# A two-graph GNN layer pair: the second graph's first aggregates as three products of halves

### What does this kernel compute?

```python
# layer 0: x0 is the input, 512 nodes x 256 features per graph
Ah = A + eye
dh = rsqrt(sum(Ah, axis=-1))
out = relu(einsum('bnm,bmf,fc->bnc', dh[:, :, None] * Ah * dh[:, None, :], x, kernel) + bias)
x1 = layernorm(x + out)
# layer 1: attention over the same A, three powers of the transition matrix
e = leaky_relu(sj[:, None, :] + si[:, :, None] + ab, 0.2)
T = A * exp(e); T = T / (sum(T, -1) + 1e-12)
H = sum over k < 3 of (T^k x1) @ Wk[k] + bk[k]
y = layernorm(x1 + relu(H))
```

### What does the change do?

For the second graph, `aggregate1` makes each of the 16 products of the first layer's aggregates as three single-pass products of halves. The adjacency's high halves are copied by ScalarE (`high_adj`) and their rests made by DVE (`low_adj`); the diagonal's halves are made by ScalarE (`high_diag`) and GpSimd (`low_diag`); the scaled product is written by ScalarE as a high half, and DVE makes the rest (`low_xkd`). The second graph's block sums move from DVE to GpSimd, ahead of its `add_loop`, and the first graph's roots of degrees are taken as one and three columns, not two and two. The first graph keeps its float32 aggregates.

```diff
-        s_hi, s_lo = m_hi, m_lo
+        ah_hi, ah_lo, s_hi, s_lo = m_hi[1], m_lo[1], m_hi, m_lo
...
-        v1_hi, v1_lo = r_hi, r_lo
+        xkd_hi, xkd_lo, v1_hi, v1_lo = r_hi[1], r_lo[1], r_hi, r_lo
...
-        xkd = [u10[g][:, :, 0, :] for g in range(GRAPHS)]
+        xkd = u10[0][:, :, 0, :]
...
+        diag_hi, diag_lo = blocks(v2_lo[1], 0), blocks(v2_lo[1], 2)
...
-                    pe.wait_ge(*((deg1_done[1], NB), (r0_done[0], 3), (r0_done[0], 2), (xkd_done[1], 1))[i])
+                    pe.wait_ge(*((deg1_done[1], NB), (r0_done[0], 3), (r0_done[0], 2), (xkd_lo_done, 1))[i])
...
-            def aggregate(g, i):
-
-                pe.wait_ge(loop_added[g], i + 1)
+            def aggregate0(i):
+
+                pe.wait_ge(loop_added[0], i + 1)
                 for j in range(NB):
                     if i == 0:
-                        pe.wait_ge(xkd_done[g], j + 1)
-                    left = diag[g][:, i, :] if j == i else at[g][:, j, rows(i)]
-                    last = pe.matmul(agg_ps(g, i), left, xkd[g][:, j, :], start=(j == 0), stop=(j == NB - 1))
-                last.then_inc(agg_done[g], 1)
+                        pe.wait_ge(xkd_done[0], j + 1)
+                    left = diag[0][:, i, :] if j == i else at[0][:, j, rows(i)]
+                    last = pe.matmul(agg_ps(0, i), left, xkd[:, j, :], start=(j == 0), stop=(j == NB - 1))
+                last.then_inc(agg_done[0], 1)
+
+            def aggregate1(i):
+
+                for j in range(NB):
+                    if i == 0:
+                        pe.wait_ge(*((diag_lo_done, 1) if j == 0 else (ah_lo_done, j + 1)))
+                        pe.wait_ge(xkd_lo_done, j + 1)
+                    left = ((diag_hi[:, i, :], diag_lo[:, i, :]) if j == i
+                            else (ah_hi[:, j, rows(i)], ah_lo[:, j, rows(i)]))
+                    last = three_passes(agg_ps(1, i), [(*left, xkd_hi[:, j, :], xkd_lo[:, j, :])],
+                                        start=(j == 0), stop=(j == NB - 1))
+                last.then_inc(agg_done[1], 1)
...
-                    pe.wait_ge(*((r0_done[0], NB) if i < 2 else (xkd_done[1], 2)))
+                    pe.wait_ge(*((r0_done[0], NB) if i < 2 else (xkd_lo_done, 2)))
...
-                    pe.wait_ge(xkd_done[1], i + 3)
+                    pe.wait_ge(xkd_lo_done, i + 3)
...
-                act.activation(xkd[g][:, i, :], xk_ps(g, i), ACT.Copy, scale=dh[g][:, i:i + 1])\
+                act.activation(xkd_hi[:, i, :] if g else xkd[:, i, :], xk_ps(g, i), ACT.Copy, scale=dh[g][:, i:i + 1])\
                    .then_inc(xkd_done[g], 1)
+
+            def high_adj(j):
+                act.wait_ge(ld_at[1][j // 2], 16)
+                act.activation(ah_hi[:, j, :], at[1][:, j, :], ACT.Copy).then_inc(ah_hi_done, 1)
+
+            def high_diag():
+                act.wait_ge(loop_added[1], NB)
+                act.activation(diag_hi[:, :, :], diag[1][:, :, :], ACT.Copy).then_inc(diag_hi_done, 1)
...
+            for j in range(NB):
+                high_adj(j)
             high_w2s()
+            high_diag()
...
+            def low_adj(j):
+                dve.wait_ge(ah_hi_done, j + 1)
+                dve.tensor_tensor(ah_lo[:, j, :], at[1][:, j, :], ah_hi[:, j, :].bitcast(F32), ALU.subtract)\
+                   .then_inc(ah_lo_done, 1)
+
+            def low_xkd(i):
+
+                dve.wait_ge(xkd_done[1], i + 1)
+                dve.scalar_tensor_tensor(xkd_lo[:, i, :], xk_ps(1, i), dh[1][:, i:i + 1],
+                                         xkd_hi[:, i, :].bitcast(F32), ALU.mult, ALU.subtract)\
+                   .then_inc(xkd_lo_done, 1)
...
-            def sum_pairs(g):
-                dve.wait_ge(blocks_summed[g], 2)
-                dve.tensor_tensor(block_sum[g][0], block_sum[g][0], block_sum[g][1], ALU.add)\
                    .then_inc(blocks_summed[g], 1)
...
+            low_adj(0)
             make_h0(0, 0)
             make_r0(0, 0)
-            sum_pair(1, 0)
+            low_adj(1)
+            low_adj(2)
             make_h0(0, 1)
             make_r0(0, 1)
+            low_adj(3)
             row_stats(0, 0, 0)
             row_stats(0, 0, 1)
-            sum_pair(1, 1)
-            sum_pairs(1)
             moments(0, 0, 0)
             moments(0, 0, 1)
             add_eps(0, 0, 0, 2)
             pick_degrees(1)
             make_h0(0, 2)
             make_r0(0, 2)
+            for i in range(NB):
+                low_xkd(i)
...
-            def root_degrees(g, i):
+            def root_degrees(g, i, n):
                 pool.wait_ge(const_done, 5)
-                pool.wait_ge(deg1_done[g], i + 2)
-                pool.tensor_tensor(dh[g][:, i:i + 2], deg1[g][:, i:i + 2], minus_half[:, 0:2], ALU.pow)\
-                    .then_inc(dh_done[g], 2)
+                pool.wait_ge(deg1_done[g], i + n)
+                pool.tensor_tensor(dh[g][:, i:i + n], deg1[g][:, i:i + n], minus_half[:, 0:n], ALU.pow)\
+                    .then_inc(dh_done[g], n)
 
             def add_loop(g, j):
                 pool.wait_ge(const_done, 5)
                 pool.wait_ge(ld_at[g][j // 2], 16)
                 pool.tensor_tensor(diag[g][:, j, :], at[g][:, j, rows(j)], ident[:, :], ALU.add)\
                     .then_inc(loop_added[g], 1)
+
+            def low_diag():
+                pool.wait_ge(diag_hi_done, 1)
+                pool.tensor_tensor(diag_lo[:, :, :], diag[1][:, :, :], diag_hi[:, :, :].bitcast(F32),
+                                   ALU.subtract).then_inc(diag_lo_done, 1)
+
+            def sum_pair(h):
+                pool.wait_ge(ld_at[1][h], 16)
+                pool.tensor_tensor(block_sum[1][h], at[1][:, 2 * h, :], at[1][:, 2 * h + 1, :], ALU.add)\
+                    .then_inc(blocks_summed[1], 1)
+
+            def sum_pairs():
+                pool.wait_ge(blocks_summed[1], 2)
+                pool.tensor_tensor(block_sum[1][0], block_sum[1][0], block_sum[1][1], ALU.add)\
+                    .then_inc(blocks_summed[1], 1)
...
-            root_degrees(0, 0)
-            root_degrees(0, 2)
+            root_degrees(0, 0, 1)
+            root_degrees(0, 1, 3)
+            sum_pair(0)
+            sum_pair(1)
+            sum_pairs()
             for j in range(NB):
                 add_loop(1, j)
+            low_diag()
             root(0, 0, 0, 2)
             make_shift(0, 0, 0, 2)
-            root_degrees(1, 0)
-            root_degrees(1, 2)
+            root_degrees(1, 0, 2)
+            root_degrees(1, 2, 2)
```

More of the change, by code:

```diff
@@ L149, in graph_layers @@
         loop_added = per_graph(sem, "loop_added")
+        ah_hi_done, ah_lo_done = sem("ah_hi_done"), sem("ah_lo_done")
+        diag_hi_done, diag_lo_done = sem("diag_hi_done"), sem("diag_lo_done")
+        xkd_lo_done = sem("xkd_lo_done")
         blocks_summed = per_graph(sem, "blocks_summed")
@@ L392, in _ @@
             score_weights()
-            aggregate(0, 0)
-            aggregate(0, 1)
+            aggregate0(0)
+            aggregate0(1)
             unturn_x(0, 2)
-            aggregate(0, 2)
+            aggregate0(2)
             degrees(1, 0, 1)
             unturn_x(0, 3)
-            aggregate(0, 3)
+            aggregate0(3)
             unturn_x(1, 0)
             unturn_x(1, 1)
-            aggregate(1, 0)
-            aggregate(1, 1)
+            aggregate1(0)
+            aggregate1(1)
             turn_x1(0, 0)
@@ L407, in _ @@
             unturn_x(1, 3)
-            aggregate(1, 2)
+            aggregate1(2)
             turn_x1(0, 2)
             turn_x1(0, 3)
-            aggregate(1, 3)
+            aggregate1(3)
             for i in range(NB):
@@ L616, in sum_pair @@
                 dve.tensor_tensor(block_sum[g][h], at[g][:, 2 * h, :], at[g][:, 2 * h + 1, :], ALU.add)\
-                   .then_inc(blocks_summed[g], 1)
-            def sum_pairs(g):
-                dve.wait_ge(blocks_summed[g], 2)
-                dve.tensor_tensor(block_sum[g][0], block_sum[g][0], block_sum[g][1], ALU.add)\
                    .then_inc(blocks_summed[g], 1)
```

### What does the profiler show before the change?

How to read it: one execution, slowest core, us unless ns; L and a number is a source line. 1 busy time by engine, 2 the same in 40 slices (tenths; PEclk the granted TensorE clock), 3 DMA queues, 4 the chain that set the end, 5 groups by cost and what they waited for, 6 DMA issues and landing times.

```text
span 83.9 us, 1458 instructions; the slowest of 8 cores (82.5 to 83.9 us)
## 1 busy us (share of the span) xinstructions
PE 73.7 (88%) x472; PEld 65.8 (78%) x472; DVE 56.8 (68%) x180; ACT 40.9 (49%) x83; POOL 33.8 (40%) x63
## 2 busy tenths in 40 slices
PE   3996599979949999999999999999999999999400
PEld 2785598678827889899688998899999999999300
DVE  2060475414896823999933679958999889999960
ACT  2410530070204926305799999999927340225220
POOL 4000009276008959722531340030630195966450
PEclk9999999999999999999999999999999999999997
DMA  1969989995100000000000000000000000000643
GB/s 18 308 90 231 189 330 349 300 335 191 42 0 0 4 0 0 0 0 0 0 0 12 4 0 0 0 0 0 8 0 0 0 0 0 0 12 0 250 149 101
DMA packets 3272, 6.13 MB, mean 73 GB/s; under 512 B 448, under 2 KB 1856, under 8 KB 3264
## 3 DMA queue, kind: packets, MB, share of 16 engines
q1 hardware_dynamic: 2976, 5.77, 22.7%
q10 hardware_dynamic: 288, 0.27, 1.0%
HBM read 4.98 MB, written 1.05 MB: 72 GB/s over the span
## 4 chain that ended last, share of the span: by engine, by line
PE 65%; DVE 14%; DMA 9%; issue 4%; ACT 2%; POOL 2%; POOLq 1%; SPq 0%; DVEq 0%; ACTq 0%
PE bank L231 14%; PE bank L233 14%; PE bank L232 14%; PE bank L297 11%; DMA xt<-in_x_t 9%; PE bank L263 3%; DVE r L627 3%; DVE r L632 3%; PE bank L242 2%; PE bank L247 2%; PE bank L308 2%; DVE stats L638 2%; PE bank L252 2%; POOL dh L890 1%; DVE y L621 1%
## 5 line engine op out<-in xcount | busy, mean ns | idle before, releaser
L901 POOL TENSOR_TENSOR rstd<-var_eps,minus_half 128x1 f32<-128x1 f32 (+1 forms) x12 | 7.3, 608 | 13.2 <-DVE var_eps L646 13.1
L915 POOL TENSOR_TENSOR u<-u,bias 128x256 f32<-128x256 f32 x8 | 6.4, 805 | 14.3 <-ACT u L457 14.2
L297 PE MATMUL bank<-u,at 128*128 128x256 f32 x48 | 12.0, 379 | 0.0
L297 PEld LDWEIGHTS bank<-u,at 128*128 128x128 f32 x48 | 8.8, 190 | 1.0
L233 PE MATMUL bank<-r_hi,m_lo 128*128 128x256 f32 x32 | 9.1, 283 | 0.0
L232 PE MATMUL bank<-r_lo,m_hi 128*128 128x256 f32 x32 | 9.1, 283 | 0.0
L231 PE MATMUL bank<-r_hi,m_hi 128*128 128x256 f32 x32 | 9.0, 283 | 0.0
L231 PE MATMUL bank<-v_hi,m_hi 128*128 128x258 f32 x32 | 9.0, 283 | 0.0
L233 PE MATMUL bank<-v_hi,m_lo 128*128 128x258 f32 x32 | 9.0, 281 | 0.0
L896 POOL TENSOR_TENSOR r<-at,ident 128x128 f32<-128x128 f32 x8 | 4.3, 563 | 11.6 <-DMA at<-in_adj_t 11.6
L232 PE MATMUL bank<-v_lo,m_hi 128*128 128x256 f32 x32 | 9.0, 280 | 0.0
(11 more groups left out here) (92 smaller groups left out, 200.3 us busy)
## 6 DMA issues: line engine op xcount, KB each, us to landing
at<-in_adj_t SPq DMA_DIRECT2D x4, 512.0 KB, 11.4
xt<-in_x_t SPq DMA_DIRECT2D x2, 256.0 KB, 5.2
xt<-in_x_t SPq DMA_DIRECT2D x1, 512.0 KB, 8.5
e_leaky<-in_w SPq DMA_DIRECT2D x2, 256.0 KB, 11.1
out<-y SPq DMA_DIRECT2D x1, 512.0 KB, 2.9
out<-y SPq DMA_DIRECT2D x4, 128.0 KB, 2.2
bk_rep<-in_bk SPq DMA_DIRECT2D x1, 384.0 KB, 12.3
kern_raw<-in_kern ACTq DMA_DIRECT2D x1, 256.0 KB, 3.5
```

What stands on the lines that cost most here:

```text
L297: last = pe.matmul(agg_ps(g, i), left, xkd[g][:, j, :], start=(j == 0), stop=(j == NB - 1))
L901: pool.tensor_tensor(rstd[layer][g][:, i:i + n], var_eps[layer][g][:, i:i + n], minus_half[:, 0:n], ALU.pow).then_inc(rstd_done[layer][g], n)
L915: pool.tensor_tensor(u10[g][:, i, 1, :], u10[g][:, i, 1, :], bias1[:, :], ALU.add)\
```

### What were the times without the change?

| what | value |
|---|---|
| median of 3 runs (lowest, highest) | 85.91 us (85.08 to 86.09) |
| the profiled execution: its own time, span of its slowest core | 85.71 us, 83.9 us |
| spans of the 8 cores | 82.5 to 83.9 us |
| busy in the span: TensorE, DVE, ScalarE, GpSimd | 73.7, 56.8, 40.9, 33.8 us |
| chain that ended last: TensorE, DVE | 65%, 14% |
| DVE's float32 addition or difference of 128x512, mean at line 671 | 688 ns |
| DVE busy from 22 to 24.8 us, and from 36.5 to 41.4 us | 2.73 of 2.80, 4.63 of 4.90 us |
| TensorE busy from 41.4 to 78.5 us | 37.07 of 37.10 us |

### What was predicted before the run?

Bound: the start of TensorE's gapless stretch (41.43 us), set by DVE behind the second graph's first two aggregates. Sum: +0.9 root, +1.0 rests, -0.6 and a little slack, about +0.8 us, or 86.7 us; range 85.2 to 88.2 us.

### What happened to the run time?

The edit cost 5.4% of the run time.

The changed kernel took 90.62 us at the median (90.26 to 92.18, 4 runs) against 85.98 us (85.08 to 86.09, 4 runs) for the kernel before: a ratio of 1.0545, with a 95% interval of 1.0492 to 1.0598. It is 4.6 us slower.

What follows compares the result with a forecast made beforehand.

Steps and rivals of the forecast that it cites:

- About 0.6 us: Second graph's first two aggregates on TensorE: three single passes per product take the pair from 3.46 to 2.9 us.
- +1.0: Start of the second graph's first aggregate: DVE's four rests of the scaled product, some 0.45 us each, feed it later.
- a little slack: Closing sum of the forecast: an unsized amount given back, taken off together with the 0.6 us.
- The freed 1.16 us becomes a wait for the scaled product.: TensorE ahead of the second graph's aggregates: its 1.16 us wait for DVE's block sums goes, but it waits for operands instead.
- +0.9 for the root: GpSimd's added sums and difference make the root at 25.25 us, the degrees' roots and the four scalings some 0.9 us later.
- The other side: GpSimd's four long operations slow beside DVE, rests hold first graph's last rows: start 2.2 us late, 88.1 us; slower 0.26.

### Why was the prediction wrong?

The range ended at 88.2 us and the time was 90.62 us. The forecast of about 0.8 us of loss was of the right sign and far too small.

**Where the kernel is bound.** It was said that the end moves with the start of TensorE's last unbroken stretch, that DVE's work ahead of it waits for the first graph's turned rows, and that these stand behind the second graph's first two aggregates. That held: behind the second graph's turned rows both kernels took about 42.5 us (core 0 before; core 4 after, the one core that kept its clock).

**What the three passes gain.** About 0.6 us was expected for the two aggregates, to be eaten by DVE's rests of the scaled product that feed the first one (+1.0), with "a little slack" of about 0.5 us taken off, for which no row was given. Between them these terms are about nothing, and that came out: from the scalings (ScalarE's scaling of the second graph's product by the roots of its degrees) to the turn of the first graph's rows it took 4.16 us before and 4.15 on the core that kept its clock. That the unfounded slack closed the sum is luck. The products of halves gained nothing in time there, and lost nothing.

**The step that failed first: "The freed 1.16 us becomes a wait for the scaled product."** It was priced as a bare wait. In fact TensorE idled three times in 3.5 us, for 1.1 (up to 1.6 on some cores), 0.4 and 1.1 us, of which only the last was for the scaled product, and on seven of eight cores its granted clock then fell from 1.00 to 0.50, so that the passes of the aggregates took 0.21 us each and not 0.12. Two cores that had run within 0.1 us of each other from about 12 us on came 2.7 us apart in this way. This is the main cause of the loss: with 20 products of zeros in those waits, and nothing else changed, the clock in this part stayed at 1.00 on every core and the kernel took 1.0259 times the kernel before (1.022 to 1.0298) instead of 1.0545. The difference of 2.9% is about 2.5 us of the 4.6. In the kernel before, the one wait of 1.16 us in this part had left the clock at 1.00, which said nothing of three.

**The step that was mis-sized: "+0.9 for the root".** The root is GpSimd's for the first graph's norm; the second graph's roots of degrees and scalings stand behind it. The scalings came 1.83 us later, not 0.9. The 0.9 was added up from GpSimd's queue alone, at the durations that its operations have undisturbed; what DVE gets ahead of the same root, four rests of the adjacency in place of its three sums, was put at nothing. But DVE's rests read two operands from SBUF while GpSimd's sums and additions of the identity read there too, and the two held each other up: four rests took 3.87 us and not 2.72 (four of 0.68 us, the median of the same form elsewhere in the changed kernel), GpSimd's third sum 1.61 us and not 1.27, its four additions of the identity 2.60 us and not 1.70. With GpSimd's sums left out and DVE's instructions unchanged, the scalings came 1.28 us earlier, and 1.28 us is what the rests and the addition of eps gave back. The remaining 0.55 us is what the rests cost in place of DVE's three sums (2.92 us against 2.06 before), and holds one last collision, a rest that took 0.91 us beside GpSimd's rest of the diagonal.

Which of DVE's operations were held up fits where their operands lie, though no run moved an operand to test it. The first rest took 1.17 us, begun while GpSimd was in its second sum, and two operations of DVE with an operand in PSUM took their usual 0.47 and 0.42 us in the midst of GpSimd's work. The addition of eps, with a single operand of two columns in SBUF, was held up too (0.50 us against 0.17), so two operands are not the whole of it. The Trainium skill, page "SBUF — State Buffer", section "SBUF: two separate sides", says that a DVE operation with two SBUF inputs and a GpSimd one that reads SBUF share a pair of ports under an exclusive lock, and that the later one waits for the whole of the other. The durations agree with that to within 0.15 us: the second sum ended at 19.57 us, 0.68 us more is 20.25, and the rest ended at 20.12.

**The other side.** The strongest way to a slower kernel was named as GpSimd running slower beside DVE and the first graph's last rows held behind DVE's rests, 2.2 us in all, or 88.1 us. The first half is right in kind, but of GpSimd's four long operations only the third sum ran slower, and DVE's rests of the adjacency, which were not named, paid as well. The second half did not show: from the scalings to the second graph's turned rows it took 13.99 us before and 13.98 on the core that kept its clock. With the clock held up by products of zeros the loss was 2.3 us, near the 2.2, which is in part luck. The fall of the clock, which more than doubled the loss, was not among the ways.

Open is how much of the 1.28 us the sums would give back if they were made without a collision and not left out, since leaving them out takes 4.1 us of work from GpSimd as well. GpSimd's last operation ahead of the root ended at 25.82 us and DVE's addition of eps at 25.84 us, so both queues would have to shorten. An estimate from the durations above: with the third sum at 1.27 and the additions at 1.70 us GpSimd would be done 1.24 us earlier, about as much as DVE, and the root would come some 0.7 us later than in the kernel before, near the 0.9 that was forecast. With the sums moved to GpSimd and no products of halves, the second graph's turned rows came 1.0 to 1.4 us earlier than before, and the kernel took 85.66 us against 86.91 us on the same chip.

### What carries over to other kernels?

A product made cheaper on TensorE is worth nothing while its operands come late, and the waits that arise cost more than their length once the clock falls: after adding up where TensorE will wait, look whether several waits lie close together, and price the products behind them at both levels of the clock. Before moving work from DVE to GpSimd, write down which of DVE's operations beside it read two operands from SBUF; where they met GpSimd's here, the durations of either engine alone did not hold. Price what both queues get, not only the one that work is moved to. The part of a change that loses can hide one that gains: here the sums on GpSimd were better by themselves, without the halves.

### What did the runs show of the hardware that was not expected?

- The same waits need not have the same effect: of two cores whose work ran within 0.1 us of each other from about 12 us on, one kept its clock at 1.00 and one went to 0.50 for some 6.8 us. A time that rests on the clock staying up is one of two times, and the slowest of the eight cores showed the worse one.
- Products of zeros held the clock up: 20 of them, of 256 columns each, saved about 2.5 us, although they are more work.
- GpSimd's work can stretch even a tiny DVE operation: the addition of eps to two columns took 0.50 us beside GpSimd's difference and 0.17 us without it.
